# Decoder layer, last stage: a buffer per group, all loads issued at once, pair rows summed on TensorE

**Profiler page.** How to read it: one execution, slowest core, us unless ns; L and a number is a source line. 1 busy time by engine, 2 the same in 40 slices (tenths; PEclk the granted TensorE clock), 3 DMA queues, 4 the chain that set the end, 5 groups by cost and what they waited for, 6 DMA issues and landing times. The chain is left out here.

```text
span 1612.2 us, 26117 instructions
## 1 busy us (share of the span) xinstructions
PE 1181.6 (73%) x6328; PEld 938.2 (58%) x6329; DVE 1238.7 (77%) x3193; ACT 687.2 (43%) x1768; POOL 642.5 (40%) x596
## 2 busy tenths in 40 slices
PE   5699899998998822125665199999999999998000
PEld 4588788887887710015555066767777776766000
DVE  4798888888878549976775287888888887876586
ACT  2275665665756410014443044444444444444133
POOL 4252350532523100003677424334333434344596
PEclk9799999999999755556665599999999999999555
DMA  2304034042242226626772412212121121210695
GB/s 88 105 1 144 27 116 143 0 143 82 61 144 66 79 66 220 222 81 229 262 253 106 122 53 64 67 59 68 58 68 60 63 65 64 65 59 27 226 360 202
DMA packets 130369, 176.79 MB, mean 110 GB/s; under 512 B 11660, under 2 KB 109712, under 8 KB 128016
## 3 DMA queue, kind: packets, MB, share of 16 engines
q1 hardware_dynamic: 117648, 142.53, 27.6%
q0 software_dynamic: 12672, 33.71, 5.5%
HBM read 114.05 MB, written 63.19 MB: 110 GB/s over the span
## 5 line engine op out<-in xcount | busy, mean ns | idle before, releaser
L1575 PE MATMUL bank<-arena 128*128 x1088 | 240.7, 380 | 0.6 <-ACT arena L1606 0.5
L1553 PE MATMUL bank<-arena 128*128 x544 | 240.5, 595 | 0.1
L1575 PEld LDWEIGHTS bank<-arena 128*128 128x128 f32 x1088 | 204.5, 190 | 27.0 <-issue 1.1
L1508 POOL DMA_INDIRECT pair_out_scratch<-arena x136 | 140.2, 1031 | 198.5 <-ACT arena L1613 164.5
L1650 DVE TENSOR_TENSOR arena<-bank,arena 128x512 f32<-128x512 f32 x136 | 94.0, 691 | 122.2 <-PE bank L1553 122.1
L1553 PEld LDWEIGHTS bank<-arena 128*128 128x128 f32 x544 | 103.9, 191 | 116.7 <-issue 115.0
L1206 POOL DMA_INDIRECT slots_scratch<-arena x128 | 124.4, 972 | 80.1 <-issue 74.0
L1606 ACT ACTIVATE arena<-bank 128x512 f32<-128x512 f32 x136 | 70.2, 603 | 169.7 <-PE bank L1565 169.7
L1623 ACT ACTIVATE arena<-arena 128x512 f32<-128x512 f32 x136 | 85.8, 631 | 131.7 <-DVE arena L1671 128.5
L497 PE MATMUL bank<-arena 128*128 128x256 f32 x512 | 116.4, 387 | 7.1 <-DVE arena L392 7.1
L497 PEld LDWEIGHTS bank<-arena 128*128 128x128 f32 x512 | 98.8, 195 | 20.7 <-issue 7.4
(11 more groups left out here) (266 smaller groups left out, 2737.4 us busy)
## 6 DMA issues: line engine op xcount, KB each, us to landing
arena<-slots_scratch SPq DMA_DIRECT2D x136, 129.0 KB, 2.2
arena<-x_dram SPq DMA_DIRECT2D x34, 512.0 KB, 4.6
arena<-ctx_rows_dram SPq DMA_DIRECT2D x32, 512.0 KB, 6.1
arena<-pair_out_scratch SPq DMA_DIRECT2D x32, 512.0 KB, 7.6
x_scratch<-arena SPq DMA_DIRECT2D x14, 1024.0 KB, 6.9
arena<-x_scratch SPq DMA_DIRECT2D x28, 512.0 KB, 8.2
arena<-ctx_cols_dram SPq DMA_DIRECT2D x16, 512.0 KB, 9.3
arena<-w_dram SPq DMA_DIRECT2D x16, 512.0 KB, 10.4
```

The lines of the kernel that those rows point to most:

```text
L1508: pool.indirect_dma_start(out=pair_out[:, :], out_offset=bass.IndirectOffsetOnAxis(ap=dest_now[j][:, u:u + 1], axis=0), in_=y[j][:, u, :], ...
L1553: ins = pe.matmul(ps[u][:, :], xs_t[:, u, c, :], pick(w1_sb, e[u])[:, :, c, :].rearrange("p e n -> p (e n)"), start=(c == 0), stop=(c == K ...
L1575: ins = pe.matmul(ps[4 + u][:, 0:D], h_t[:, u, c, :], pick(w2_sb, e[u])[:, :, c, :].rearrange("p e n -> p (e n)"), start=(c == 0), stop=(c ...
```

**Old kernel.**

| | before |
|---|---|
| median of 3 runs | 1610.1 us |
| the profiled execution | 1613.96 us, span 1612.2 us |
| TensorE, VectorE, ScalarE, GpSimd busy in the span | 73%, 77%, 43%, 40% |
| last scatter of the expert stage issued | 1488.40 us |
| first transfer issued in the last stage | 1494.12 us |
| first addition of `ya` and `yb` | 1505.50 us |
| bytes moved in 1490:1612 | 31.75 MB |
| last operation of VectorE ends | 1607.26 us |

**Task.**

```python
x = x + attention(layernorm(x))              # sparse attention, 16 heads
x = x + aligned(ctx_1024, layernorm(x))      # dynamic time warping
x = x + ffn(layernorm(x))                    # 8 experts, each row goes to 2
```

```python
out = jnp.einsum('ted,te->td', y, combine)   # the two chosen experts' rows, weighted and added
out = _ln(out + xf, ln_g, ln_b)              # layer norm with gain and bias
```

**Modification.** Each of the 8 groups has its own `ya`, `yb` and `res`; the result `z` is written over `ya`. SyncE issues all loads without a wait. TensorE adds `ya` and `yb` by two products with the identity in one PSUM bank per two sequences; the statistics and the normalisation read PSUM. The deviation is a square root on ScalarE and a reciprocal on VectorE. Gain, residual and store go by halves of a group. The wait for the last scatters moves from GpSimd's queue to SyncE's.

```diff
+                for j in range(2):
+                    for u in range(U):
+                        sp.wait_ge(y_out[j][u], 16 * (NU // 2 + (NU % 2 and j == 0)))
...
-                for j in range(2):
-                    for u in range(U):
-                        pool.wait_ge(y_out[j][u], 16 * (NU // 2 + (NU % 2 and j == 0)))
...
-        ya, yb, res_b, mix, z = ([carve(G, D) for _ in range(2)] for _ in range(5))
-        res = x2
+        held_x2 = x2
+        ya, yb = ([carve(G, D) for _ in range(NG)] for _ in range(2))
+        res = held_x2 + [carve(G, D) for _ in range(NG - 2)]
+        z = ya
...
+        HALVES = (slice(0, G // 2), slice(G // 2, G))
+        group = [NG - 2, NG - 1] + list(range(NG - 2))
...
+        def mix(f, i):
+
+            return ps[(f % 2) * BANKS + i][:, :]
...
+                for f, g in enumerate(group):
+                    for h, half in enumerate(HALVES):
+                        for k, t in enumerate((ya[f], yb[f])):
+                            sp.dma_start(t[:, half].unsqueeze(1),
+                                         y_rows[k][bass.ds(g, 1), :, half].rearrange("n p g d -> p n g d"))\
+                              .then_inc(rows_in[f][h], 16)
+                    if f == 0:
+                        sp.dma_start(b_sb, ln_b.partition_broadcast(P)).then_inc(ln_in, 16)
+                        sp.dma_start(g_sb, ln_g.partition_broadcast(P)).then_inc(ln_in, 16)
+                    if f > 1:
+                        load_packed(sp, res[f], x2_dram, g, res_in[f])
+                for f, g in enumerate(group):
+                    for h, half in enumerate(HALVES):
+                        sp.wait_ge(out_ready, f * 2 + h + 1)
+                        sp.dma_start(out[g * G + h * G // 2:g * G + (h + 1) * G // 2].rearrange("g p d -> p g d"),
+                                     z[f][:, half]).then_inc(out_stored, 16)
+                sp.wait_ge(out_stored, 32 * NG)
...
+                for f in range(NG):
+                    if f > 1:
+                        pool.wait_ge(res_in[f], 32)
+                    pool.tensor_tensor(res[f], res[f], b_sb.unsqueeze(1).to_broadcast([P, G, D]), ALU.add)\
+                        .then_inc(res_ready, 1)
+
+            @block.tensor
+            def _(pe):
+                for f in range(NG):
+                    if f > 1:
+                        pe.wait_ge(z_normed, (f - 1) * G)
+                    for i in range(BANKS):
+                        if i % 2 == 0:
+                            pe.wait_ge(rows_in[f][i // 2], 32)
+                        for t in (ya[f], yb[f]):
+                            ins = pe.matmul(mix(f, i), ident[:, :], t[:, 2 * i:2 * i + 2, :].rearrange("p g d -> p (g d)"),
+                                            start=(t is ya[f]), stop=(t is yb[f]))
+                        ins.then_inc(mix_psum, 1)
...
+                for f in range(NG):
+                    j = f % 2
+                    act.wait_ge(moments_d, f * G + G)
+                    act.activation(deviation[j], norms[j][1][:, :, 1], ACT.Sqrt, bias=eps_col[:, 0:1])\
+                       .then_inc(deviation_d, 1)
+                    act.wait_ge(shift_done, f + 1)
                     for b in range(G):
+                        act.activation(z[f][:, b, :], mix(f, b // 2)[:, (b % 2) * D:(b % 2 + 1) * D], ACT.Identity,
+                                       bias=shift[j][:, b:b + 1], scale=norms[j][2][:, b:b + 1]).then_inc(z_normed, 1)
...
+                for f in range(NG + 1):
+                    j = f % 2
+                    stats, moments, rstd = norms[j]
+                    if f < NG:
+                        for b in range(G):
+                            dve.wait_ge(mix_psum, f * BANKS + (b // 2 + 1))
+                            dve.bn_stats(stats[:, b, :], mix(f, b // 2)[:, (b % 2) * D:(b % 2 + 1) * D])\
+                               .then_inc(stats_d, 1)
                         for b in range(G):
                             dve.wait_ge(stats_d, f * G + (b + 1))
                             apart(dve)
                             dve.bn_aggr(moments[:, b, :], stats[:, b, :]).then_inc(moments_d, 1)
+                    if f > 0:
+                        scaled(f - 1, 0)
+                    if f < NG:
+                        dve.wait_ge(deviation_d, f + 1)
+                        dve.reciprocal(rstd, deviation[j]).then_inc(rstd_d, 1)
+                        dve.wait_ge(rstd_d, f + 1)
+                        dve.scalar_tensor_tensor(shift[j], moments[:, :, 0], -1.0, rstd, ALU.mult, ALU.mult)\
+                           .then_inc(shift_done, 1)
+                    if f > 0:
+                        added(f - 1, 0)
+                        scaled(f - 1, 1)
+                        added(f - 1, 1)
```

More of the change, by code:

```diff
@@ L1680, in decoder_layer @@
         carve = carver()
-        ya, yb, res_b, mix, z = ([carve(G, D) for _ in range(2)] for _ in range(5))
-        res = x2
+        held_x2 = x2
+        ya, yb = ([carve(G, D) for _ in range(NG)] for _ in range(2))
+        res = held_x2 + [carve(G, D) for _ in range(NG - 2)]
+        z = ya
         norms = [(carve(G, 6), carve(G, 2), carve(G)) for _ in range(2)]
-        product, shift = ([carve(G) for _ in range(2)] for _ in range(2))
+        deviation, shift = ([carve(G) for _ in range(2)] for _ in range(2))
@@ L1687, in decoder_layer @@
         g_sb = carve(D)
         b_sb = carve(D)
+        assert carve.at() <= below_held
+        HALVES = (slice(0, G // 2), slice(G // 2, G))
+        group = [NG - 2, NG - 1] + list(range(NG - 2))
         ln_in = sem("ln_in")
[L1690 to L1694, removed]
@@ L1695, in decoder_layer @@
-        eps_d, product_done, shift_done, z_normed, z_scaled = (
-            sem("eps_d"), sem("product_done"), sem("shift_done"), sem("z_normed", FREE), sem("z_scaled"))
-        res_ready, out_ready = sem("res_ready"), sem("out_ready", FREE)
-        y_rows = pair_out.rearrange("(k n p g) d -> k n p g d", k=2, p=P, g=G)
[L1700 to L1707, removed]
+        rows_in = [[sem(f"rows_in{f}_{h}") for h in range(2)] for f in range(NG)]
@@ new lines, in decoder_layer @@
+        res_in = [sem(f"res_in{f}") for f in range(NG)]
+        mix_psum = sem("mix_psum")
+        stats_d, moments_d, deviation_d, rstd_d = (
+            sem("stats_d"), sem("moments_d"), sem("deviation_d"), sem("rstd_d"))
+        shift_done, z_normed, z_scaled = sem("shift_done"), sem("z_normed"), sem("z_scaled")
+        res_ready, out_ready, out_stored = sem("res_ready"), sem("out_ready"), sem("out_stored")
+        y_rows = pair_out.rearrange("(k n p g) d -> k n p g d", k=2, p=P, g=G)
@@ L1749, in _ @@
                 pool.wait_ge(ln_in, 32)
[L1751 to L1763, removed]
@@ L1764, in _ @@
-                turns(pool, turn)
+                for f in range(NG):
[15 more added lines that the diff above has]
+                        ins.then_inc(mix_psum, 1)
@@ L1766, in _ @@
             @block.scalar
             def _(act):
-                def normed(g, j, u):
-                    act.wait_ge(shift_done, g + 1)
-                    act.wait_ge(out_stored[j], u * 16 + FREE)
-                    for b in range(G):
[L1772 to L1777, removed]
+                for f in range(NG):
[4 more added lines that the diff above has]
+                    act.wait_ge(shift_done, f + 1)
+                    for b in range(G):
+                        act.activation(z[f][:, b, :], mix(f, b // 2)[:, (b % 2) * D:(b % 2 + 1) * D], ACT.Identity,
+                                       bias=shift[j][:, b:b + 1], scale=norms[j][2][:, b:b + 1]).then_inc(z_normed, 1)
@@ L1781, in _, with scaled, added @@
                 dve.wait_ge(ln_in, 32)
[L1783 to L1790, removed]
+                def scaled(f, h):
+                    part = z[f][:, HALVES[h]]
+                    dve.wait_ge(z_normed, f * G + (h + 1) * G // 2)
+                    dve.tensor_tensor(part, part, g_sb.unsqueeze(1).to_broadcast([P, G // 2, D]), ALU.mult)\
+                       .then_inc(z_scaled, 1)
+                def added(f, h):
+                    part = z[f][:, HALVES[h]]
+                    dve.wait_ge(z_scaled, f * 2 + h + 1)
+                    dve.wait_ge(res_ready, f + 1)
+                    dve.tensor_tensor(part, part, res[f][:, HALVES[h]], ALU.add).then_inc(out_ready, 1)
+                for f in range(NG + 1):
+                    j = f % 2
+                    stats, moments, rstd = norms[j]
+                    if f < NG:
                         for b in range(G):
-                            dve.bn_stats(stats[:, b, :], mix[j][:, b, :]).then_inc(stats_d, 1)
+                            dve.wait_ge(mix_psum, f * BANKS + (b // 2 + 1))
+                            dve.bn_stats(stats[:, b, :], mix(f, b // 2)[:, (b % 2) * D:(b % 2 + 1) * D])\
+                               .then_inc(stats_d, 1)
                         for b in range(G):
```

**After the run.** The kernel now needs 0.84% less time.

The changed kernel took 1596.43 us, the median of 5 runs (1595.23 to 1600.16); the kernel before took 1610.1 us (1607.73 to 1614.59). The ratio is 0.9916, 95% interval 0.9894 to 0.9938: 13.7 us less, a gain of 0.8%.

A forecast was written before the change was run, and what follows sets the result against it. Transfers were taken to bound the last stage: 58 us of loads plus 32 us of stores from 1497.5 give 1587.5, VectorE's path about 1588 too. The span ends near 1590 instead of 1612, so the median falls 22 to 1588 us, range 1579 to 1600.

The forecast's parts named there:

- The steady part is bound by transfers: Last stage, kernel before: DMA engines 0.99 busy at 342 GB/s in 1550:1562, VectorE 10.33 of 12 us; little left to win.
- 90 us of transfers: Last stage: about 58 us for 23.1 MB of loads plus 32 us for 8.4 MB of stores, from 1497.5 to 1587.5.
- 1 MB was put at 4 us: A steady group's 1.05 MB store gets about 4 of about 12 us, or 262 GB/s: 32 us for all stores.
- the assumed start at 1497.5: Time in the last stage from which the 90 us of loads and stores were counted, to end at 1587.5.
- The share of 0.99: DMA busy share in 1550:1562 of the kernel before, at 342 GB/s, read as the steady part being bound by transfers.
- VectorE needs 9.2 us a group: Last stage: VectorE loses the 2.29 us addition, keeps about 8.3 us per group, say 9.2 with small operations.
- The written sum: VectorE's path: group 1's statistics at about 1517, six groups of 9.2 us, then 10 us, ending at about 1588.
- Its last term: End of VectorE's path in the last stage: 10 us of last arithmetic and half store after six groups.
- The first groups wait for TensorE: Start of the last stage: the first group waits for TensorE, so group 1's statistics come at about 1517.
- TensorE's clock rises within 5 us of dense work: Last stage: clock 0.50 after idling, 0.91 within 5 us of dense work; costs only the first group, 7.1 us a group at full clock.
- The way to end slower: Gaps between groups keep TensorE at 0.50: products take 112 us, 1501 to 1613, ending about 1625; chance of slower 0.04.

**Why the prediction came near, and where it was wrong.**

The prediction was 1588 us, in a range of 1579 to 1600; 1596.4 was measured. It forecast a fall of 22 us and 13.7 came. The direction and the range held; two steps behind the number did not, and they erred to opposite sides. That the time fell inside the range is in part luck: with GpSimd's bias additions left out the kernel took 1575.5 us, below the range, and 21 us of contention, which the prediction did not have, brought it back in.

**The main cause of the measured outcome.** VectorE sets the pace of the last stage. The change took the addition of the two rows off it (18.3 us) and nearly all of its wait for ScalarE (17.8 us in the kernel before), and let it start 2.6 us earlier after the last scatter. In return its operations with two SBUF inputs now run into GpSimd's bias additions, and each that does stands still until GpSimd's instruction ends: 21.7 us. With GpSimd's additions left out the kernel took 1575.5 us, 20.9 less than the change; with the sum back on VectorE it took 1610.7 us, the time of the kernel before. Of the 35 us between 1610.1 and 1575.5 (where the output lacks the bias), 21 were lost again to this contention. With the sum on VectorE and no bias additions it took 1589.8 us, so the moved sum is worth 14 us and the early loads, the halves, the shorter way to the deviation and the moved wait together about 21; contention took those 21 back. Of the latter parts only the early loads were tried by themselves.

Why did the kernel before not pay? There, too, GpSimd added the bias in instructions of 4.5 us, but it made the deviation between them, so from the third on an addition began when VectorE was at the statistics, which it does not disturb (2.71 us for eight, with it and without). VectorE lost only 2.2 us (20.5 instead of 18.3 in the multiplication by the gain); GpSimd lost more. The timeline of the kernel before has GpSimd's power operation (L378), which makes the inverse deviation, first beside VectorE's statistics and then beside an addition of VectorE, and after that a bias addition (L1755) that begins beside the statistics:

```profile
1513.37 2.71 DVE L1792 BATCH_NORM_STATS2 arena<-arena 128x6 f32<-128x256 f32 x8
1513.54 1.67 POOL L378 TENSOR_TENSOR arena<-arena,exponents 128x8 f32<-128x8 f32 x1
...
1522.95 2.29 DVE L1803 TENSOR_TENSOR arena<-arena 128x2048 f32<-128x2048 f32 x1
1523.10 3.66 POOL L378 TENSOR_TENSOR arena<-arena,exponents 128x8 f32<-128x8 f32 x1
1525.15 2.29 DVE L1789 TENSOR_TENSOR arena<-arena 128x2048 f32<-128x2048 f32 x1
...
1527.48 2.71 DVE L1792 BATCH_NORM_STATS2 arena<-arena 128x6 f32<-128x256 f32 x8
...
1527.88 4.53 POOL L1755 TENSOR_TENSOR arena<-arena 128x2048 f32<-128x2048 f32 x1
...
1532.03 2.53 DVE L1799 TENSOR_TENSOR arena<-arena 128x2048 f32<-128x2048 f32 x1 [1.30 <-ACT arena L1772]
```

The power operation took 1.67 us and 3.66 us for the same 8 numbers: here GpSimd came second and waited. VectorE's next addition, at 1525.15, took its usual 2.29 us although the power operation ran until 1526.76, so the small operation did not hold VectorE up; why not stays open. The bias addition ran until 1532.41 and cost the multiplication of 1532.03 only 0.24 us. The change freed GpSimd from the deviation, so its additions follow the arrival of the residual, at any point of VectorE's group. What the Trainium skill says of this pair of engines ("SBUF — State Buffer", section "SBUF: two separate sides") is that they have one pair of ports in common and that it is "an exclusive lock, not a bandwidth split", between a VectorE operation with two SBUF inputs and a GpSimd operation that reads SBUF. The runs agree for the bias additions: cut into eight pieces, with the same bytes moved, they gave 11.7 us back. The addition of 1525.15 beside the power operation is a row that shows no such lock.

Point by point:

- *The steady part is bound by transfers, and 90 us of transfers end the stage at 1587.5.* This step failed. The loads were sized rightly: 23.1 MB at 410 GB/s, 56 us. The stores were not: 1 MB was put at 4 us (262 GB/s) from a window in which loads and stores ran mixed. Without GpSimd's additions the stores, by themselves for 12 us, moved 383 GB/s: 2.7 us for 1 MB, 22 us for 8.4 MB. That makes 78 us instead of 90, which from the assumed start at 1497.5 would end at 1575.5, and in the changed kernel the DMA engines were about half busy from 1556 on. The share of 0.99 did not mean that nothing else could set the pace. What mixing loads and stores costs by itself no run shows. The half that held: with the loads held back by two groups, as before, the kernel took 1605.6 us and TensorE waited 15 us for rows. Loads held back do cost, and issuing them early is worth 9 us.
- *VectorE needs 9.2 us a group.* This is the step that missed the measured time. Left alone it needs 8.2: without GpSimd's additions the statistics of group 1 and of group 7 ended 49.1 us apart. In the changed kernel they were 68.8 us apart, 11.5 a group: waiting for GpSimd was a term that the step did not have. The kernel before showed a sign of it, 2562 ns for the multiplication against 2292 for the addition of the same size; it was taken as a constant and not as a wait that depends on when GpSimd runs. The written sum also has a slip: 1517, 55 and 10 us make 1582, not 1588. Its last term was short too: from the end of group 7's statistics to the end of the span the changed kernel took 13.7 us, not 10.
- *The first groups wait for TensorE, group 1's statistics come at about 1517, 28.6 us after the last scatter.* Right: 27.0 us after it.
- *TensorE's clock rises within 5 us of dense work, so the low clock costs only the first group, and then a group takes 7.1 us.* Right for the start only: 0.58 in 1492:1500, 1.00 in 1500:1512, and groups of 7.13 us. When VectorE was held up, TensorE stood idle. After 7.4 and 6.7 us without a product its clock was 0.50 at 1545 and 1561, and those groups took 9.4 and 9.6 us; a third took 8.8 us, with 0.50 in 1523:1526. VectorE was busy without a break meanwhile, so it cost nothing. The way to end slower, with TensorE at 0.50 throughout, did not come.

**What to carry to other kernels.**

When work is taken off the engine that sets the pace, look at what the freed or shifted neighbours will now run beside it. A GpSimd addition between SBUF tensors cost nothing beside VectorE's statistics, aggregates and reciprocals, but held up an operation with two SBUF inputs for the rest of its instruction: start it at a known point of VectorE's work, or cut it into short instructions. A high DMA share alone did not show a limit here: it was 0.99 at 342 GB/s and 1.03 at 410. Divide the bytes by the rate of loads and of stores, each by itself, before taking the transfers for the limit.

**What the runs showed of the hardware that was not expected.**

- An operation on 128x8 numbers, 0.17 us alone, took 4.25 us beside GpSimd's addition of 128x2048, while a reciprocal of the same size took 0.20 us. The wait is recorded as busy time of the waiting instruction: VectorE's busy time in the stage rose from 83.8 to 91.0 us although the addition of the rows was taken off it.
- Cut into eight, GpSimd's additions took 67.2 us instead of 37.9 while VectorE's delay fell from 21.7 to 7.6 us. The two took turns, a piece of GpSimd and an operation of VectorE.
- Loads with 4 KB pieces ran at 409 to 411 GB/s in each window of 12 us for 48 us on end beside busy VectorE, TensorE and GpSimd, and at the same rate (409) without GpSimd.
- Stores in 512 KB halves with 1 KB pieces, by themselves, moved 383 GB/s, 0.93 of the rate of the loads.
